# Graph attention and expert layers on one core: the router's logits folded by transposes instead of matmuls, and the second attention layer's message sums taken from messages split in two parts

## The chip, the cores and the metric

One core of a Trainium2 chip runs the whole program in one launch. The metric is the device time of that launch in microseconds (us). Times before: 3738.19, 3734.83 and 3735.45, median 3735.45.

## The reference

20000 nodes with 256 features each. The program computes two graph attention layers over 10000 edges (`src` to `dst`, sorted by `dst`) plus one self loop per node, adds the result to the input, and then a block of eight experts, each with three matrix products, weighted by a softmax router:

```
def gat_conv(x, src, dst, W, a_s, a_d, b, heads, ch):
    h = (x @ W).reshape(-1, heads, ch)
    al_s = jnp.einsum('nhc,hc->nh', h, a_s)
    al_d = jnp.einsum('nhc,hc->nh', h, a_d)
    e = jax.nn.leaky_relu(al_s[src] + al_d[dst], NEG_SLOPE)
    m = jax.ops.segment_max(e, dst, num_segments=N)
    ex = jnp.exp(e - m[dst])
    denom = jax.ops.segment_sum(ex, dst, num_segments=N)
    alpha = ex / denom[dst]
    out = jax.ops.segment_sum(alpha[:, :, None] * h[src], dst, num_segments=N)
    return out.reshape(-1, heads * ch) + b
...
feat = jnp.mean(x, axis=0)
w = jax.nn.softmax(feat @ Wr + br, axis=-1)
h = jnp.einsum('bfd,edh->bfeh', x, W1) + b1
h = jax.nn.relu(_bn(h, g1, be1, m1, v1))
h = jnp.einsum('bfeh,ehk->bfek', h, W2) + b2
h = jax.nn.relu(_bn(h, g2, be2, m2, v2))
y = jnp.einsum('bfeh,ehd->bfed', h, Wo) + bo
return jnp.einsum('bfed,fe->bfd', y, w)
...
x = x + _L0_gnn_ref(_layernorm(x, axis=-1), edge_index, ...)
x = x + _L0_ffn_ref(_layernorm(x, axis=-1)[None], ...)[0]
```

## The kernel before, in words

The nodes go through in "supers" of 512 rows (SUPER = 4 tiles of 128); there are 40, the last of which has one tile. Two stages come first and stay as they are: the first layer's projection, and its aggregation over the sorted edges. The last stage, `phase_experts`, holds the second layer's aggregation and the experts, and every engine runs its own instruction stream there, tied to the others by semaphores alone.

**The order of the work.** `experts(eng, stages, between, gather, norm)` writes one order for all engines. For each super i there are eight steps e, and in each step three slots. In slot 0 TensorE computes the first product of expert e+1 (`first`), in slot 1 the second product of expert e (`second`), in slot 2 the third product of expert e-1 (`third`). Behind each slot comes a piece of the normalisation and routing of super i+1 (`norm`) and a piece of the aggregation of super i+2 (`gather`); both are numbered n = 3e + slot, so n runs from 0 to 23. An engine does in slot n what stands for it there, in that order, and nothing overtakes.

**Exactness.** The experts' products work on numbers split into a high part of type float32r and a low remainder, and add three products (`dense` and `third`): high by high, low by high, high by low. ScalarE makes h and its high part with two activations per 128x512 block (L1209), VectorE the remainder (L1341).

**The router (`norm`).** In slot 7 four float32r matmuls make 16 rows of half logits in `misc` (8 from the high part of the weights, 8 from the low one); ScalarE copies them to `logitT` (16x512). In slot 9 TensorE multiplies each 128 columns of `logitT` by `fold`, a 16x8 matrix of zeros and ones that adds the halves; VectorE adds the bias, takes the maximum, and so on:

```
pe.wait_ge(logitT_ready, i + 1)
for j in range(w):
    ins = nc.tensor.matmul(misc[:, 0, j * NE:(j + 1) * NE], logitT[:, j * P:(j + 1) * P], v["fold"][:],
                           start=True, stop=True)
```

**The aggregation (`gather`).** GpSimd fetches for each tile the rows of the source nodes (`gat`, 258 columns: 256 features and the two attention terms) and of the target nodes (`gad`) by indirect DMA. In slot 8 VectorE builds `sel`, a 0/1 matrix of 128x128 per tile that says which edge goes to which node, and the scores. Slots 11 and 17 find the maximum over each node's edges. In slot 17 VectorE writes `df`; in slot 18 ScalarE takes its exponential `ex` (L1187); in slot 19 VectorE multiplies the gathered rows by it (L1258 to L1261) and signals `msg_ready`. In slots 21 and 23 TensorE sums the messages of two tiles each with `sel` as the stationary operand (L1395, plain float32, `misc[:, t, 0:258]`), and VectorE forms the new rows (L1270 to L1280), which release the second pair and later the next normalisation. The waiting calls are `msg_ready` on TensorE in slot 21 and `x2_ready` in slot 23.

For the first two supers both parts run before the experts start, with nothing else to do. `hold` waits for a semaphore with an instruction of its own and then counts up `waits_passed`; in slot 17 TensorE already uses it.

## Time and profile before

| | before |
|---|---|
| median of 3 runs | 3735.45 us |
| the profiled execution | 3737.77 us |
| its span | 3735.1 us |
| TensorE matmul busy (PE) | 3512.6 us |
| TensorE weight load busy (PEld) | 2987.2 us |
| VectorE busy (DVE) | 2560.8 us |
| ScalarE busy (ACT) | 2149.2 us |
| GpSimd busy (POOL) | 747.9 us |

Busy times overlap. Matmuls are pipelined: a matmul's record lasts longer than the distance to the next one's start, so the cost of a matmul in a stream is that distance, and the chain of waits (the work that ended last, followed back from the end) gives it directly as pieces of elapsed time. In the rows below "x4" is the number of instructions in a piece; "idle" and "<-" name the gap before an instruction and what ended it.

### The profile page before, as it was taken

Reading aid. Unit: us, or ns where it says so; the run is one execution under the profiler, and the core shown is the slowest. Engines: PE = TensorE matmul, PEld = TensorE weight load, DVE = VectorE, ACT = ScalarE, POOL = GpSimd, SP = SyncE. Lnnn points to the kernel's source line nnn. Section 1 sums busy time; section 2 is a strip of 40 time slices with the busy share of each in tenths; the row PEclk is TensorE's granted clock in tenths of the full one; section 3 lists DMA queues with packets and bytes.
Section 4 is the critical chain, followed back from the end, with each engine's and each line's share of the span. In section 5 each row is a group of like instructions: output and inputs, shape, how many; then the busy total and the mean of one; then the engine's idle time right before and its main releaser. Section 6 shows DMA issues by size and latency. Waiting matters only on the chain.

```text
span 3735.1 us, 61631 instructions
## 1 busy us (share of the span) xinstructions
PE 3512.6 (94%) x20023; PEld 2987.2 (80%) x20023; DVE 2560.8 (69%) x6516; ACT 2149.2 (58%) x3525; POOL 747.9 (20%) x793
## 2 busy tenths in 40 slices
PE   7877888749999999999999999999999999999999
PEld 5666766638888888888888888888888888888888
DVE  6546777647667667776776677767677767677675
ACT  2443444416666666666666666666666666666666
POOL 3435333131112111211121112111111211121110
PEclk9998999959999999999999999999999999999999
DMA  7545555321111111111111111111111111111110
GB/s 193 179 160 146 150 151 143 105 61 35 29 37 50 30 29 41 47 29 30 41 46 30 29 48 40 29 30 51 36 30 29 55 33 29 30 56 31 29 24 13
DMA packets 192309, 222.41 MB, mean 60 GB/s; under 512 B 58141, under 2 KB 166515, under 8 KB 191995
## 3 DMA queue, kind: packets, MB, share of 16 engines
q1 hardware_dynamic: 133194, 125.73, 11.9%
q0 software_dynamic: 28800, 85.56, 7.6%
q10 hardware_dynamic: 30000, 7.07, 0.9%
q8 instruction: 180, 2.95, 0.3%
q14 instruction: 135, 1.10, 0.1%
HBM read 154.97 MB, written 63.32 MB: 58 GB/s over the span
## 4 chain that ended last, share of the span: by engine, by line
PE 78%; issue 1%; DVE 1%; POOL 0%; DMA 0%; ACT 0%; ACTq 0%; DVEq 0%; POOLq 0%
PE e_u L1445 48%; PE e_y L1477 24%; PE e_misc L1395 2%; PE e_misc L1420 1%; PE e_misc L1414 1%; PE e_misc L1407 1%; PE e_misc L1434 1%; PE e_misc L1426 0%; POOL e_gat L1163 0%; PE e_misc L1386 0%; POOL e_gad L1163 0%; DMA e_gad<-h_table,e_targets 0%; PE e_misc L1380 0%; PE e_misc L1381 0%; DVE e_xin L1280 0%
## 5 line engine op out<-in xcount | busy, mean ns | idle before, releaser
L1209 ACT ACTIVATE e_h<-e_u,bn_shift,bn_scale 128x512 f32<-128x512 f32 (+1 forms) x1280 | 986.8, 771 | 1066.5 <-PE e_u L1445 1066.4
L1341 DVE TENSOR_TENSOR e_h_lo<-e_h,e_h_hi 128x512 fp32r<-128x512 f32 (+1 forms) x1280 | 920.2, 725 | 800.0 <-ACT e_h_hi L1209 751.8
L1209 ACT ACTIVATE e_h_hi<-e_u,bn_shift,bn_scale 128x512 fp32r<-128x512 f32 (+1 forms) x1280 | 976.0, 762 | 0.0
L1477 PE MATMUL e_y<-Wo_hi,e_h_hi 128*128 128x256 f32 x2512 | 709.4, 282 | 1.0 <-DVE e_acc L1358 1.0
L1477 PE MATMUL e_y<-Wo_lo,e_h_hi 128*128 128x256 f32 x2512 | 701.8, 279 | 0.0
L1477 PE MATMUL e_y<-Wo_hi,e_h_lo 128*128 128x256 f32 x2512 | 700.8, 279 | 0.0
L1358 DVE SCALAR_TENSOR_TENSOR e_acc<-e_y,e_share,e_acc 128x256 f32<-128x256 f32 x1256 | 526.8, 476 | 49.2 <-PE e_y L1477 48.6
L1445 PE MATMUL e_u<-e_z_hi,fW_hi 128*128 128x512 f32 (+1 forms) x1280 | 515.4, 403 | 20.6 <-issue 20.4
L1154 POOL TENSOR_TENSOR e_rstd<-e_vare,eps_half 128x4 f32<-128x4 f32 x40 | 57.1, 1428 | 2280.3 <-DVE e_vare L1296 2280.3
L1445 PE MATMUL e_u<-e_h_hi,fW_hi 128*128 128x512 f32 (+1 forms) x1280 | 513.5, 401 | 0.0
L1445 PE MATMUL e_u<-e_z_lo,fW_hi 128*128 128x512 f32 (+1 forms) x1280 | 503.2, 393 | 0.0
L1445 PE MATMUL e_u<-e_h_lo,fW_hi 128*128 128x512 f32 (+1 forms) x1280 | 503.1, 393 | 0.0
L1445 PE MATMUL e_u<-e_z_hi,fW_lo 128*128 128x512 f32 (+1 forms) x1280 | 502.5, 393 | 0.0
L1445 PE MATMUL e_u<-e_h_hi,fW_lo 128*128 128x512 f32 (+1 forms) x1280 | 502.1, 392 | 0.0
L1477 PEld LDWEIGHTS e_y<-Wo_hi,e_h_hi 128*128 128x128 f32 x2512 | 472.6, 188 | 15.4 <-DVE e_h_lo L1341 1.2
L1477 PEld LDWEIGHTS e_y<-Wo_lo,e_h_hi 128*128 128x128 f32 x2512 | 472.7, 188 | 10.5
L1477 PEld LDWEIGHTS e_y<-Wo_hi,e_h_lo 128*128 128x128 f32 x2512 | 472.3, 188 | 0.0
L1445 PEld LDWEIGHTS e_u<-e_z_hi,fW_hi 128*128 128x128 f32 x1280 | 241.2, 188 | 71.7 <-issue 26.8
L1445 PEld LDWEIGHTS e_u<-e_z_lo,fW_hi 128*128 128x128 f32 x1280 | 241.1, 188 | 56.2
L1445 PEld LDWEIGHTS e_u<-e_h_lo,fW_hi 128*128 128x128 f32 x1280 | 240.6, 188 | 56.4
L1445 PEld LDWEIGHTS e_u<-e_h_hi,fW_lo 128*128 128x128 f32 x1280 | 240.7, 188 | 52.7
L1445 PEld LDWEIGHTS e_u<-e_h_hi,fW_hi 128*128 128x128 f32 x1280 | 240.5, 188 | 52.9
(199 smaller groups left out, 4281.0 us busy)
## 6 DMA issues: line engine op xcount, KB each, us to landing
h_table<-hrow POOLq DMA_DIRECT2D x40, 528.0 KB, 3.8
g_own<-h_table SPq DMA_DIRECT2D x20, 1056.0 KB, 10.3
h_table<-g_res SPq DMA_DIRECT2D x20, 1032.0 KB, 7.5
e_own<-h_table SPq DMA_DIRECT2D x40, 516.0 KB, 3.9
xin<-in_x SPq DMA_DIRECT2D x39, 512.0 KB, 3.7
e_xin<-in_x SPq DMA_DIRECT2D x39, 512.0 KB, 5.0
out<-e_acc SPq DMA_DIRECT2D x39, 512.0 KB, 3.2
stage_fW<-in_L_ffn_W ACTq DMA_DIRECT2D x16, 256.0 KB, 7.5
```

The costliest lines, as they stand in the source:

```text
L1154: nc.gpsimd.tensor_tensor(rstd[:], vare[:], v["eps_half"][:, 0:SUPER], ALU.pow).then_inc(rstd_ready, 1)
L1209: ins = nc.scalar.activation(o[:, c, 0:w], up[l][:, c, 0:w], ACT.Relu, bias=shift[l][:, e, c:c + 1], scale=scale[l][:, e, c:c + 1])
L1341: nc.vector.tensor_tensor(h_lo[l][e % 2][:, c, 0:w], h[l][:, c, 0:w], h_hi[l][e % 2][:, c, 0:w].bitcast(F32), ALU.subtract).then_inc(lo_re ...
L1358: ins = nc.vector.scalar_tensor_tensor(out=acc[b][:, j, :], in0=yp[:, j, :], scalar=share[b][:, j, e:e + 1], in1=acc[b][:, j, :], op0=ALU. ...
L1395: ins = nc.tensor.matmul(misc[:, t, 0:COLS], sel[:, 2 * q + t, :], gat[:, 2 * q + t, :], start=True, stop=True)
L1407: ins = nc.tensor.transpose(misc[:, c, j * P:(j + 1) * P], z[:, j, c * P:(c + 1) * P], ident[:])
L1414: ins = nc.tensor.matmul(misc[0:2 * NE, 0, 0:w * P], ww[:, c, :], zz[:, c, 0:w * P], start=(n_ == 0), stop=(n_ == len(terms) - 1))
L1420: ins = nc.tensor.matmul(misc[:, 0, j * NE:(j + 1) * NE], logitT[:, j * P:(j + 1) * P], v["fold"][:], start=True, stop=True)
L1434: ins = nc.tensor.matmul(both[:, j, :], shareT[:, j * P:(j + 1) * P], v["bo3"][:], start=True, stop=True)
L1445: ins = nc.tensor.matmul(up[l][:, c, 0:w], ww[:, e, k, c * P:(c + 1) * P], rr[:, k, 0:w], start=(n == 0), stop=(n == len(terms) - 1))
L1477: ins = nc.tensor.matmul(yp[:, j, :], hh[:, c, j * P:(j + 1) * P], ww[:, e, c, :], start=(n == 0), stop=(n == len(terms) - 1))
```

## The change

Four things, all in `phase_experts` but for where some buffers live:

1. **Router, slot 9.** The four matmuls with `fold` become four transposes of `logitT`, whose result has 16 columns per tile. VectorE adds the bias to the one half and then, with one more operation, the other half. TensorE's wait becomes a `hold`. `fold` is gone.
2. **Messages, slots 18 and 19.** ScalarE, behind its exponential, waits for its own result and writes `msg_hi`, the rows times `ex` rounded to float32r, with four activations of 128x256. VectorE writes the two extra columns into `both_w`, splits them with a copy and a subtraction, each behind a wait for the operation before it, waits for ScalarE's `msg_hi_ready`, and writes the remainder `msg_lo` over `gat` with four operations of 128x256. Before, it was one operation of 128x1024.
3. **Sums, slots 21 and 23.** `sel` is now float32r, and each tile's sum is two float32r matmuls (`msg_hi`, then `msg_lo`, accumulated) in place of one float32 matmul.
4. **Room.** `tile_base`, `starts_i` and `b1_col` move to the part of the memory that is given back before the last stage.

```diff
@@ act: gather
                 if n == 18:
                     act.wait_ge(df_ready, s + 1)
                     nc.scalar.activation(ex[:], df[:], ACT.Exp).then_inc(ex_ready, 1)
+                    act.wait_ge(ex_ready, s + 1)
+                    wait_count(act, sums_ready, 2 * s)
+                    for j in range(G):
+                        ins = nc.scalar.activation(msg_hi[:, j, 0:D], gat[:, j, 0:D], ACT.Copy, scale=ex[:, 0, j:j + 1])
+                    ins.then_inc(msg_hi_ready, 1)
@@ dve: gather
                 if n == 19:
                     dve.wait_ge(ex_ready, s + 1)
-                    nc.vector.scalar_tensor_tensor(out=gat[:, :, AL_D], in0=ex[:, 1], scalar=-1.0, in1=misc[:, 1, G:2 * G],
+                    nc.vector.scalar_tensor_tensor(out=both_w[:, :, 1], in0=ex[:, 1], scalar=-1.0, in1=misc[:, 1, G:2 * G],
                                                    op0=ALU.add, op1=ALU.mult)
-                    nc.vector.tensor_scalar(gat[:, :, AL_S], ex[:, 0], 1.0, None, ALU.mult)
-                    nc.vector.tensor_tensor(gat[:, :, 0:D], gat[:, :, 0:D], ex[:, 0].unsqueeze(2).broadcast_to([P, G, D]),
-                                            ALU.mult).then_inc(msg_ready, 1)
+                    chain_g.link(nc.vector.tensor_scalar(both_w[:, :, 0], ex[:, 0], 1.0, None, ALU.mult))
+                    chain_g.link(nc.vector.tensor_copy(msg_hi[:, :, D:COLS], both_w[:]))
+                    nc.vector.tensor_tensor(msg_lo[:, :, D:COLS], both_w[:], msg_hi[:, :, D:COLS].bitcast(F32), ALU.subtract)
+                    dve.wait_ge(msg_hi_ready, s + 1)
+                    for j in range(G):
+                        ins = nc.vector.scalar_tensor_tensor(out=msg_lo[:, j, 0:D], in0=gat[:, j, 0:D], scalar=ex[:, 0, j:j + 1],
+                                                             in1=msg_hi[:, j, 0:D].bitcast(F32), op0=ALU.mult, op1=ALU.subtract)
+                    ins.then_inc(msg_ready, 1)
@@ dve: norm
                     dve.wait_ge(logit_ready, i + 1)
-                    lg = misc[:, 0, 0:w * NE].rearrange("p (j e) -> p j e", j=w)
-                    chain.link(nc.vector.tensor_tensor(logit[:, 0:w], lg, v["br_row"][:].unsqueeze(1).broadcast_to([P, w, NE]), ALU.add))
+                    lg = misc[:, 0, 0:w * 2 * NE].rearrange("p (j s e) -> p j s e", j=w, s=2)
+                    chain.link(nc.vector.tensor_tensor(logit[:, 0:w], lg[:, :, 0], v["br_row"][:].unsqueeze(1).broadcast_to([P, w, NE]), ALU.add))
+                    chain.link(nc.vector.tensor_tensor(logit[:, 0:w], logit[:, 0:w], lg[:, :, 1], ALU.add))
@@ pe: gather
                     for t in range(2):
-                        ins = nc.tensor.matmul(misc[:, t, 0:COLS], sel[:, 2 * q + t, :], gat[:, 2 * q + t, :], start=True, stop=True)
+                        for part_of in (msg_hi, msg_lo):
+                            ins = nc.tensor.matmul(misc[:, t, 0:COLS], sel[:, 2 * q + t, :], part_of[:, 2 * q + t, :],
+                                                   start=(part_of is msg_hi), stop=(part_of is msg_lo))
@@ pe: norm
-                    pe.wait_ge(logitT_ready, i + 1)
+                    hold(pe, logitT_ready, i + 1, v["waits_passed"])
                     for j in range(w):
-                        ins = nc.tensor.matmul(misc[:, 0, j * NE:(j + 1) * NE], logitT[:, j * P:(j + 1) * P], v["fold"][:],
-                                               start=True, stop=True)
+                        ins = nc.tensor.transpose(misc[:, 0, j * 2 * NE:(j + 1) * 2 * NE], logitT[:, j * P:(j + 1) * P],
+                                                  ident[0:2 * NE, 0:2 * NE])
```

How the instructions stand now, at three places of the repeated part of the program. The line numbers of the changed program differ from those of the old one (L1209 became L1215, L1341 L1353, L1358 L1370, L1395 L1408, L1445 L1459). "e_gat" as an output is now `msg_lo`, which lies over `gat`.

ScalarE around slot 18, before (e_h and e_h_hi are the activations of the experts' layers; the last four belong to the second product of expert 6):

```order
L1209 ACTIVATE e_h<-e_u,bn_shift,bn_scale 128x512 [waits e_h1_lo_ready,e_u1_ready]
L1209 ACTIVATE e_h_hi<-e_u,bn_shift,bn_scale 128x512
L1186 REGISTER_ALU
L1187 ACTIVATE e_ex<-e_df 128x8 [waits e_df_ready]
L1209 ACTIVATE e_h<-e_u,bn_shift,bn_scale 128x512 [waits e_h2_lo_ready,e_u2_ready]
L1209 ACTIVATE e_h_hi<-e_u,bn_shift,bn_scale 128x512
```

and now:

```order
L1215 ACTIVATE e_h<-e_u,bn_shift,bn_scale 128x512 [waits e_h1_lo_ready,e_u1_ready]
L1215 ACTIVATE e_h_hi<-e_u,bn_shift,bn_scale 128x512
L1187 REGISTER_ALU
L1188 ACTIVATE e_ex<-e_df 128x8 [waits e_df_ready]
L51 REGISTER_ALU [waits e_ex_ready]
L1192 ACTIVATE e_msg_hi<-e_gat,e_ex 128x256 [waits e_sums_ready]
L1192 ACTIVATE e_msg_hi<-e_gat,e_ex 128x256 x3
L1215 ACTIVATE e_h<-e_u,bn_shift,bn_scale 128x512 [waits e_h2_lo_ready,e_u2_ready]
L1215 ACTIVATE e_h_hi<-e_u,bn_shift,bn_scale 128x512
```

A wait for its own exponential and four activations now stand between the exponential and the activations of expert 6's second layer.

VectorE from the remainders of expert 6's second layer through slot 19 to the accumulation of expert 5's result, before:

```order
L1341 TENSOR_TENSOR e_h_lo<-e_h,e_h_hi 128x512 [waits e_h2_hi_ready] x2
L1258 SCALAR_TENSOR_TENSOR e_gat<-e_ex,e_misc 128x4 [waits e_ex_ready]
L1260 TENSOR_SCALAR e_gat<-e_ex 128x4
L1261 TENSOR_TENSOR e_gat<-e_gat,e_ex 128x4x256
L1358 SCALAR_TENSOR_TENSOR e_acc<-e_y,e_share,e_acc 128x256 [waits e_y_taken,e_y_ready,e_acc_ready]
```

and now:

```order
L1353 TENSOR_TENSOR e_h_lo<-e_h,e_h_hi 128x512 [waits e_h2_hi_ready] x2
L1264 SCALAR_TENSOR_TENSOR e_both_w<-e_ex,e_misc 128x4 [waits e_ex_ready]
L1266 TENSOR_SCALAR e_both_w<-e_ex 128x4
L85 REGISTER_ALU
L1267 CAST e_msg_hi<-e_both_w 128x4x2 [waits e_agg_chain]
L85 REGISTER_ALU
L1268 TENSOR_TENSOR e_gat<-e_both_w,e_msg_hi 128x4x2 [waits e_agg_chain]
L1271 SCALAR_TENSOR_TENSOR e_gat<-e_gat,e_ex,e_msg_hi 128x256 [waits e_msg_hi_ready]
L1271 SCALAR_TENSOR_TENSOR e_gat<-e_gat,e_ex,e_msg_hi 128x256 x3
L1370 SCALAR_TENSOR_TENSOR e_acc<-e_y,e_share,e_acc 128x256 [waits e_y_taken,e_y_ready,e_acc_ready]
```

Three operations became eight, two of them behind a wait for VectorE's own last result, and the messages still come behind the remainders of expert 6, which come behind ScalarE.

TensorE around slot 21, now (the old program has two rows of L1395 there, one per tile; a plain float32 matmul is one row here and two instructions in the trace):

```order
L1459 MATMUL e_u<-e_z_lo,fW_hi 128x512
L1408 MATMUL e_misc<-e_msg_hi,e_sel 128x258 [waits e_msg_ready]
L1408 MATMUL e_misc<-e_gat,e_sel 128x258
L1408 MATMUL e_misc<-e_msg_hi,e_sel 128x258
L1408 MATMUL e_misc<-e_gat,e_sel 128x258
L1459 MATMUL e_u<-e_h_hi,fW_hi 128x512 [waits e_h2_hi_ready,e_h1_lo_ready]
```

The wait stays at the head of the sums; the second product of expert 7 is queued behind it.

## Rows read from the trace of the kernel before

**Rows 1.** The page: busy time and share per engine; chain that ended last, by engine

```profile
PE 3512.6 (94%) x20023; PEld 2987.2 (80%) x20023; DVE 2560.8 (69%) x6516; ACT 2149.2 (58%) x3525; POOL 747.9 (20%) x793
PE 78%; issue 1%; DVE 1%; POOL 0%; DMA 0%; ACT 0%; ACTq 0%; DVEq 0%; POOLq 0%
```

**Rows 2.** The chain in order of time, one super: start us, us, what

```profile
2033.32 2.80 PE e_u L1445 x12
2036.12 0.98 PE e_misc L1420 x8
2037.11 2.99 PE e_u L1445 x12
...
2054.76 0.47 PE e_misc L1434 x4
...
2060.82 0.15 PE e_misc L1386
2060.97 0.06 PE e_misc L1387
2061.03 5.79 PE e_u L1445 x24
...
2072.42 0.87 PE e_misc L1395 x4
...
2078.90 0.87 PE e_misc L1395 x4
...
2093.76 0.87 PE e_misc L1407 x8
```

**Rows 3.** Timeline of ScalarE, same super: start us, us, engine line, operation, [idle before]

```profile
2065.40 0.21 ACT L1187 ACTIVATE e_ex<-e_df 128x8 f32<-128x8 f32 x1
2065.50 0.78 ACT L1209 ACTIVATE e_h<-e_u,bn_shift,bn_scale 128x512 f32<-128x512 f32 x1
2066.16 0.78 ACT L1209 ACTIVATE e_h_hi<-e_u,bn_shift,bn_scale 128x512 fp32r<-128x512 f32 x1
...
2071.15 0.78 ACT L1209 ACTIVATE e_h<-e_u,bn_shift,bn_scale 128x512 f32<-128x512 f32 x1 [2.84 <-PE e_u L1445]
```

**Rows 4.** Timeline of VectorE, same super

```profile
2061.72 0.15 DVE L1252 TENSOR_TENSOR e_mx<-e_misc,e_sc 128x4 f32<-128x4 f32 x1
2061.91 0.17 DVE L1253 TENSOR_TENSOR e_df<-e_sc,e_mx 128x8 f32<-128x8 f32 x1
...
2068.95 0.15 DVE L1258 SCALAR_TENSOR_TENSOR e_gat<-e_ex,e_misc 128x4 f32<-128x4 f32 x1
2069.02 0.17 DVE L1260 TENSOR_SCALAR e_gat<-e_ex 128x4 f32<-128x4 f32 x1
2069.09 1.22 DVE L1261 TENSOR_TENSOR e_gat<-e_gat,e_ex 128x1024 f32<-128x1024 f32 x1
2070.22 1.66 DVE L1358 SCALAR_TENSOR_TENSOR e_acc<-e_y,e_share,e_acc 128x256 f32<-128x256 f32 x4
...
2075.97 0.88 DVE L1280 SCALAR_TENSOR_TENSOR e_xin<-e_part,e_wgt,e_xin 128x256 f32<-128x256 f32 x2
```

**Rows 5.** Timeline of TensorE's matmuls at slot 21, same super

```profile
2072.26 1.03 PE L1395 MATMUL e_misc<-e_gat,e_sel 128*128 128x258 f32 x4
```

**Rows 6.** Groups of instructions: shapes, count, busy us, mean ns, idle before

```profile
L1194 ACT ACTIVATE e_z_hi<-e_misc 128x512 fp32r<-128x512 f32 x78 | 42.1, 598 | 17.0 <-PE e_misc L1407 17.0
L385 ACT ACTIVATE zT<-zTp 128x1024 f32<-128x1024 f32 x40 | 40.8, 1023 | 51.0 <-PE zTp L509 50.9
L1209 ACT ACTIVATE e_h<-e_u,bn_shift,bn_scale 128x512 f32<-128x512 f32 x1248 | 972.0, 779 | 1057.0 <-PE e_u L1445 1057.0
L1407 PE MATMUL e_misc<-ident,e_z 128*128 128x128 f32 x314 | 41.7, 276 | 6.9 <-DVE e_z L1300 6.9
```

**Rows 7.** Timeline around the first super's sums, before the experts start

```profile
763.88 1.22 DVE L1261 TENSOR_TENSOR e_gat<-e_gat,e_ex 128x1024 f32<-128x1024 f32 x1
...
765.15 2.09 PE L1395 MATMUL e_misc<-e_gat,e_sel 128*128 128x258 f32 x4 [2.30 <-DVE e_gat L1261]
```

More of the change, by code:

```diff
@@ L137, in gnn_ffn @@
         iota_row = sb(top, "iota_row", [P, TILE])
-        tile_base = sb(top, "tile_base", [P, NT])
         eps_half = sb(top, "eps_half", [P, 16])
@@ L141, in gnn_ffn @@
         place = sb(top, "place", [P, NT])
-        starts_i = sb(top, "starts_i", [1, NT], I32)
         bad = sb(top, "bad", [P, 1])
         bad_i = sb(top, "bad_i", [1, 1], I32)
-        b1_col = sb(top, "b1_col", [P, HID // P])
         b2_row = sb(top, "b2_row", [P, D])
@@ L153, in gnn_ffn @@
         Wr_b = sb(top, "Wr_b", [P, KD, 2 * NE], F32R)
-        fold = sb(top, "fold", [2 * NE, NE])
         br_row = sb(top, "br_row", [P, NE])
@@ L159, in gnn_ffn @@
         with ExitStack() as tables:
+            tile_base = sb(tables, "tile_base", [P, NT])
+            starts_i = sb(tables, "starts_i", [1, NT], I32)
+            b1_col = sb(tables, "b1_col", [P, HID // P])
             W1x = sb(tables, "W1x", [P, KD, W1COLS])
@@ L441, in _ @@
             nc.vector.tensor_tensor(v["Wr_a"][:, :, NE:2 * NE], Wr_sb[:], hi.bitcast(F32), ALU.subtract)
-            nc.vector.tensor_tensor(v["fold"][:], ident[0:2 * NE, 0:NE], ident[0:2 * NE, NE:2 * NE], ALU.add)
             setup.link(nc.vector.tensor_copy(v["bo3"][:], bo_all[:]))
@@ L1008, in phase_experts @@
         own = T("own", [P, G, COLS])
-        sel = T("sel", [P, G, TILE])
+        sel = T("sel", [P, G, TILE], F32R)
         rep = T("rep", [P, G])
@@ L1019, in phase_experts @@
         ex = T("ex", [P, 2, G])
+        msg_hi = T("msg_hi", [P, G, COLS], F32R)
+        msg_lo = gat.bitcast(F32R)
+        both_w = T("both_w", [P, G, 2])
         wgt = T("wgt", [P, 2, 2])
@@ L1046, in phase_experts @@
         (own_loaded, gathered, list_copied, xb_ready, sc_ready, rows_ready, rows_taken, runs_ready, max_ready, df_ready, ex_ready,
-         msg_ready, sums_ready, x2_ready, agg_chain, news_set, clamped) = (
+         msg_hi_ready, msg_ready, sums_ready, x2_ready, agg_chain, news_set, clamped) = (
             S(n) for n in ("own_loaded", "gathered", "list_copied", "xb_ready", "sc_ready", "rows_ready", "rows_taken", "runs_ready",
-                           "max_ready", "df_ready", "ex_ready", "msg_ready", "sums_ready", "x2_ready", "agg_chain", "news_set", "clamped"))
+                           "max_ready", "df_ready", "ex_ready", "msg_hi_ready", "msg_ready", "sums_ready", "x2_ready", "agg_chain", "news_set", "clamped"))
         (var_ready, rstd_ready, z_ready, zT_ready, z_hi_ready, z_lo_ready, logit_ready, exp_in, exp_ready, share_ready,
@@ L1223, in _ @@
         def _(dve):
-            chain = Chain(dve, dve_chain, 8)
-            chain_g = Chain(dve, agg_chain, 12)
+            chain = Chain(dve, dve_chain, 9)
+            chain_g = Chain(dve, agg_chain, 14)
             nc.vector.memset(share3[:].bitcast(F32), 0.0)
```

## Prediction

> **What bounds the kernel now.** The page comes first: TensorE's matmuls are busy for 94% of the span, and the chain of waits lies on TensorE for 78% of it [rows 1]. The rest of the chain is the stages ahead of the experts, which the change leaves alone. Second, the chain in order of time through one super [rows 2]: one piece of TensorE follows the other without a gap. A product of 12 matmuls takes 2.80 us wherever it stands alone. So in this stage a microsecond taken from TensorE's stream is a microsecond of the program, as long as nobody makes TensorE wait. Third, to see who could, the timelines of ScalarE and VectorE around slots 17 to 23 [rows 3, 4], and the place in TensorE's stream where the sums wait for the messages [rows 5].
>
> A difference of 0.2% (about 7.5 us) is what a measurement of this kernel can tell from no change. The profiled execution took 3737.8 us against a median of 3735.45; I work in differences and apply them to the median.
>
> **Sums (slots 21, 23): shorter on TensorE.** A piece for two tiles takes 0.87 us and is four instructions, two per plain float32 matmul of 258 columns [rows 2]. Afterwards it is also four, but of type float32r. The nearest row for these is the bias product L1434: four float32r matmuls of 256 columns in 0.47 us [rows 2], 0.117 each. So 0.87 becomes 0.47, and 0.40 is saved. Of the 80 such pieces 76 lie in the repeated part (38 supers, two each): **minus 30.4 us**.
>
> **Folding (slot 9): shorter on TensorE.** The eight instructions of four float32 matmuls take 0.98 us, and the product behind them takes 2.99 in place of 2.80, since the next weights cannot load under so short a matmul: 1.17 in all [rows 2]. The nearest row for small transposes behind a `hold` is slot 17: 0.15 + 0.06, and 5.79 in place of two times 2.80 behind them, 0.40 for two [rows 2]. That includes what the `hold` costs, since slot 17 has one. Each further transpose is taken at 0.109, from eight of them in 0.87 [rows 2]: 0.40 + 2 x 0.109 = 0.62. Saved: 0.55 in each of 38 supers, **minus 20.9 us**. The extra addition on VectorE (about 0.19 with its wait, like one link in slot 17 [rows 4]) delays the logits; TensorE's next step that needs them comes two slots of 2.80 later [rows 2], so I cost it at nothing. Without that cover it would be 7 us.
>
> [...]
>
> **Messages (slots 18, 19): later than before.** None of this work is on TensorE, but TensorE waits for its end in slot 21, and the change makes it later twice over.
>
> First, ScalarE. Today the exponential starts at 2065.40 and expert 6's activations start 0.10 later, at 2065.50 [rows 3]. Then four scaled copies of 128x256 come between. The price of one: 1024 columns take 1023 ns and 512 take 598, so 0.83 ns a column and 386 ns for 256 columns; the two per-partition operands of L1209 add 779 - 598 = 181, so one adds 90: 476 ns. Neighbours overlap by about 0.10 (0.66 us from start to start at 0.78 each) [rows 3, 6]. That leaves 0.376 a copy; I take 0.39, since their source is another memory than in these rows. With the exponential's own 0.21 and some 0.05 for the wait on it, the activations start at 2065.40 + 0.21 + 0.05 + 4 x 0.39 = 2067.22, **1.72 later**. What is queued behind: expert 6's activations, then VectorE's remainders of expert 6, and behind those, in order, slot 19. ScalarE itself catches up, as it is idle for 2.84 us before its next product [rows 3].
>
> Second, VectorE. Slot 19 takes 1.36 from 2068.95 to 2070.31 today [rows 4]. The new one: 0.07 to the second operation; 0.21 each for two operations behind a wait for the last result (0.17 and 0.04, as L1252 to L1253); 0.07; then four subtractions. Four operations of this shape take 1.66 and two take 0.88, so 0.39 from one to the next and 0.49 for the last [rows 4]: with 0.40, 3 x 0.40 + 0.48. Sum 2.24, **0.88 more**. The wait for ScalarE's copies costs nothing there: VectorE is behind expert 6's activations, and these are behind the copies.
>
> So the messages are ready at 2070.31 + 2.60 = 2072.91. TensorE's sums start 0.05 after that (765.10 to 765.15 in [rows 7]), at 2072.96, but TensorE could have started at 2072.26 [rows 5]. The cover was 1.90 us and the delay is 2.60: **a wait of 0.70 us in each of 38 supers, plus 26.6 us**. That a wait appears at all is the main thing that I forecast besides the two savings.
>
> Its bounds. Below: the per-partition operand costs nothing, 0.29 a copy, and the wait is 0.30 (11 us). Above: neither the copies (0.48) nor the subtractions (0.48) overlap, and the wait is 1.30 (49 us). I stand nearer the lower end, since overlapping is what all rows of these shapes show.
>
> What is late next: the accumulation behind slot 19 moves by 2.60 too, and so, at most, does the end of slot 21's work on VectorE, from 2076.85 [rows 4] to 2079.45. TensorE would ask for it at 2078.74 + 0.70 - 0.40 = 2079.04 (0.16 before the piece of [rows 2], as at slot 21). Between the accumulation's end (2071.88) and 2075.97 VectorE has only two remainders and three tiny operations to do [rows 4], so over a microsecond of that is idle and takes up the delay. I cost it at nothing; at its worst, 0.41 x 38, it is 15 us.
>
> **Ahead of the experts.** The first two supers' aggregation stands bare. There the chain gets longer by about 2.03 us each (copies and subtractions one after the other, 0.05 + 3 x 0.39 + 0.48 + 0.05 + 1.68 from the exponential's end to the messages, in place of 0.05 + 1.36). Its four sums take 2.09 us a pair at a low clock [rows 7], and half of that goes: 4 x 1.04 saved against 4.1 lost. Nothing remains. The moved buffers issue nothing here.
>
> **Sum.** -30.4 - 20.9 + 26.6 = **-24.7 us**: 3713.1 for an execution like the profiled one, 3710.8 on the median. I say 3711. With the wait between 0.30 and 1.30 the case spans 3696 to 3734.
>
> **The rivals.**
>
> - *No wait at all.* The savings come whole, -51.3: **3684**. For it: ScalarE has 42% of its time free [rows 1]. Against: it would need the messages less than 1.90 late, and the copies alone make 1.72. Chance 0.10.
> - *The wait eats everything, or more.* Same place, slot 21. At a wait of 1.35 the gain is nil, and it is slower than can be told from no change from 1.55 on, that is when the messages come 3.45 later; at 1.60 the time is -51.3 + 60.8, **3745**. That takes copies of some 0.50 and subtractions of 0.48 without overlap, and something of the 0.41 in slot 23. For it: each of these was read from another instruction than the one to come. Against: overlap in every row of such shapes [rows 3, 4]. Chance 0.14, of which 0.05 is slower by over 0.2%.
> - *The sums do not get shorter.* A float32r matmul of 258 columns could cost what each of the float32 pair costs now, 0.217, since rows show only 256 and 512 columns for that type. The 30.4 go, the wait stays: -20.9 + 26.6, **3741**. Two columns more should not change it. Chance 0.05.
> - *The transposes do not overlap.* Four at 276 ns [rows 6] and 0.19 behind them make 1.29 against 1.17: the 20.9 turn into +4.6, and the time is **3736**. [...] Chance 0.04.
>
> **How the numbers follow.** The forecast has 0.67. Faster by over 0.2%: 0.65 of it and the first rival's 0.10. Within 0.2%: 0.02 of the forecast, 0.09 of the second rival, 0.02 of the third, 0.04 of the last. Slower: 0.05 and 0.03. The range runs from 3692 to 3737: it leaves out the first rival and what is slower, under 2 in 10 together.
>
> **What would show it.** Right: the sums' pieces at 0.47, the folding at about 0.4 with a product of 2.99 behind, four copies at 0.37 to 0.42 from start to start, and in each super an idle time of about 0.7 us of TensorE before the sums, put down to VectorE's last subtraction; slot 23 without one. Wrong: no such idle time, one above 1.3 us, or one in slot 23 as well; sums that still take 0.87.

## The result and the profile after

The changed kernel takes **3679.56 us** (median of 4 runs, 3677.55 to 3681.99) against 3736.82 for the kernel before in the same comparison (4 runs, 3734.83 to 3739.32): ratio 0.9847, 95% interval 0.983 to 0.9864. That is 57 us faster, where I forecast 25; the time lies below my range (3692 to 3737). The profiled execution took 3678.43 us with a span of 3676.7; the span before was 3735.1, so the two traces differ by 58.4 us.

The page of the kernel after: busy time per engine, TensorE's instruction queue, the chain by engine. The first and last line answer to [rows 1].

```profile
PE 3447.7 (94%) x19866; PEld 2959.8 (80%) x19866; DVE 2595.2 (71%) x6755; ACT 2189.0 (60%) x3685; POOL 744.7 (20%) x793
...
q8 instruction: 36, 0.59, 0.1%
...
PE 67%; ACT 6%; issue 3%; DVE 3%; POOL 0%; DMA 0%; ACTq 0%; DVEq 0%; POOLq 0%
```

ScalarE and VectorE, 0 and 1% of the chain before, now hold 6 and 3% of it, at TensorE's expense: before slot 21 the chain now runs through ScalarE's copies and VectorE's subtractions. Most of the 3% of "issue" are short gaps between those steps. The instruction queue q8 fetched 36 times; the page of the kernel before says

```profile
q8 instruction: 180, 2.95, 0.3%
```

which none of my steps had looked at.

The chain of the kernel after, in order of time, from slot 21 of one super to slot 9 of the next norm (answers to [rows 2]):

```profile
2046.14 1.28 DVE e_gat L1271 x3
2047.42 0.04 issue
2047.46 0.75 PE e_misc L1408 x4
2048.22 2.75 PE e_u L1459 x12
2050.96 2.87 PE e_y L1491 x24
2053.84 0.48 PE e_misc L1408 x4
2054.32 5.46 PE e_u L1459 x24
...
2081.11 2.75 PE e_u L1459 x12
2083.86 0.35 PE e_misc L1434 x4
2084.20 2.95 PE e_u L1459 x12
```

The sums' pieces (L1408) are 0.48 in slot 23 and 0.75 behind the wait in slot 21, from 0.87. The folding is 0.35 with a product of 2.95 behind it, from 0.98 and 2.99. What I had not looked for stands between them: 12 e_u (the experts' first and second products) take 2.74 or 2.75 in place of 2.80, 24 e_y (the third products) take 2.87 in place of 2.80.

TensorE's timeline at slot 21 (answers to [rows 5]) shows the forecast wait; in brackets the idle time and what ended it:

```profile
2046.41 0.39 PE L1459 MATMUL e_u<-e_z_lo,fW_hi 128*128 128x512 f32 x1
2047.46 0.39 PE L1408 MATMUL e_misc<-e_msg_hi,e_sel 128*128 128x258 f32 x1 [0.66 <-DVE e_gat L1271]
```

ScalarE and VectorE in the same super (answers to [rows 3, 4]):

```profile
2039.85 0.20 ACT L1188 ACTIVATE e_ex<-e_df 128x8 f32<-128x8 f32 x1
2040.16 1.71 ACT L1192 ACTIVATE e_msg_hi<-e_gat,e_ex 128x256 fp32r<-128x256 f32 x4
2041.78 0.76 ACT L1215 ACTIVATE e_h<-e_u,bn_shift,bn_scale 128x512 f32<-128x512 f32 x1
```

```profile
2045.18 0.15 DVE L1264 SCALAR_TENSOR_TENSOR e_both_w<-e_ex,e_misc 128x4 f32<-128x4 f32 x1
...
2045.74 1.67 DVE L1271 SCALAR_TENSOR_TENSOR e_gat<-e_gat,e_ex,e_msg_hi 128x256 fp32r<-128x256 f32 x4
```

The activations start 1.93 behind the exponential's start (0.10 before); slot 19 on VectorE takes 2.23 from start to end (1.36 before).

Last, the place where the repeated part goes back to its start (the loop makes 17 passes of two supers each, so it goes back 16 times). The chain of the kernel before there, and its waits (waiting engine and line, releaser: us in total, times, longest):

```profile
2003.66 0.87 PE e_misc L1395 x4
2004.53 1.53 issue
2006.06 5.86 PE e_u L1445 x24
```

```profile
PE e_u L1445 <- issue: 20.4, 16, 1.5
```

"issue" is time in which TensorE waited for nothing that the profile shows. It stood there 16 times, 1.27 us in the mean, and the 24 products behind it took 5.86 in place of 5.60. The kernel after has no such row: it goes back without a pause. Its chain at a return, where the products of 24 follow the sums at once:

```profile
1978.40 2.87 PE e_y L1491 x24
1981.28 0.48 PE e_misc L1408 x4
1981.76 5.46 PE e_u L1459 x24
```

### The profile page after: what moved, and what is told of

The parts are those of the page before. It is cut to its first block, busy times and chain, and to the rows that moved or that the text cites. A ratio compares the mean times of both kernels' runs of the same rounds, so it can differ in the third digit from the quotient of the medians.

```text
span 3676.7 us, 61897 instructions
## 1 busy us (share of the span) xinstructions
PE 3447.7 (94%) x19866; PEld 2959.8 (80%) x19866; DVE 2595.2 (71%) x6755; ACT 2189.0 (60%) x3685; POOL 744.7 (20%) x793
## 4 chain that ended last, share of the span: by engine, by line
PE 67%; ACT 6%; issue 3%; DVE 3%; POOL 0%; DMA 0%; ACTq 0%; DVEq 0%; POOLq 0%
PE e_u L1459 40%; PE e_y L1491 22%; ACT e_h_hi L1215 3%; DVE e_gat L1271 2%; ACT e_msg_hi L1192 1%; ACT e_h L1215 1%; PE e_misc L1408 1%; PE e_misc L1428 1%; PE e_misc L1421 1%; PE e_misc L1448 1%; PE e_misc L1440 0%; PE e_misc L1434 0%; POOL e_gat L1164 0%; DVE e_msg_hi L1267 0%; PE e_misc L1398 0%
## 5 line engine op out<-in xcount | busy, mean ns | idle before, releaser
L1215 ACT ACTIVATE e_h<-e_u,bn_shift,bn_scale 128x512 f32<-128x512 f32 (+1 forms) x1280 | 988.2, 772 | 968.3 <-PE e_u L1459 968.3
L1353 DVE TENSOR_TENSOR e_h_lo<-e_h,e_h_hi 128x512 fp32r<-128x512 f32 (+1 forms) x1280 | 916.7, 729 | 702.9 <-ACT e_h_hi L1215 696.1
L1215 ACT ACTIVATE e_h_hi<-e_u,bn_shift,bn_scale 128x512 fp32r<-128x512 f32 (+1 forms) x1280 | 977.3, 763 | 0.0
L1491 PE MATMUL e_y<-Wo_hi,e_h_lo 128*128 128x256 f32 x2512 | 710.0, 283 | 0.0
L1491 PE MATMUL e_y<-Wo_lo,e_h_hi 128*128 128x256 f32 x2512 | 709.9, 283 | 0.0
L1370 DVE SCALAR_TENSOR_TENSOR e_acc<-e_y,e_share,e_acc 128x256 f32<-128x256 f32 x1256 | 526.9, 476 | 51.2 <-PE e_y L1491 50.4
L1459 PE MATMUL e_u<-e_z_hi,fW_hi 128*128 128x512 f32 (+1 forms) x1280 | 506.1, 395 | 0.1
L1459 PE MATMUL e_u<-e_h_hi,fW_hi 128*128 128x512 f32 (+1 forms) x1280 | 499.1, 390 | 0.0
L1459 PE MATMUL e_u<-e_z_hi,fW_lo 128*128 128x512 f32 (+1 forms) x1280 | 498.6, 390 | 0.0
L1459 PE MATMUL e_u<-e_z_lo,fW_hi 128*128 128x512 f32 (+1 forms) x1280 | 495.9, 387 | 0.0
L1459 PE MATMUL e_u<-e_h_lo,fW_hi 128*128 128x512 f32 (+1 forms) x1280 | 495.3, 387 | 0.0
L1459 PE MATMUL e_u<-e_h_hi,fW_lo 128*128 128x512 f32 (+1 forms) x1280 | 495.0, 387 | 0.0
L1491 PEld LDWEIGHTS e_y<-Wo_hi,e_h_hi 128*128 128x128 f32 x2512 | 480.2, 191 | 13.8 <-DVE e_h_lo L1353 1.2
L1491 PEld LDWEIGHTS e_y<-Wo_lo,e_h_hi 128*128 128x128 f32 x2512 | 480.5, 191 | 9.4
L1491 PEld LDWEIGHTS e_y<-Wo_hi,e_h_lo 128*128 128x128 f32 x2512 | 480.2, 191 | 0.0
L1459 PEld LDWEIGHTS e_u<-e_z_lo,fW_hi 128*128 128x128 f32 x1280 | 241.1, 188 | 52.0
L1459 PEld LDWEIGHTS e_u<-e_h_lo,fW_hi 128*128 128x128 f32 x1280 | 240.4, 188 | 49.4
L1459 PEld LDWEIGHTS e_u<-e_h_hi,fW_hi 128*128 128x128 f32 x1280 | 240.4, 188 | 46.0
L1459 PEld LDWEIGHTS e_u<-e_h_hi,fW_lo 128*128 128x128 f32 x1280 | 240.6, 188 | 45.0
L1459 PEld LDWEIGHTS e_u<-e_z_hi,fW_hi 128*128 128x128 f32 x1280 | 241.8, 189 | 42.7 <-ACT e_h_hi L1215 0.6
```

Source lines behind the costliest of these rows:

```text
L1215: ins = nc.scalar.activation(o[:, c, 0:w], up[l][:, c, 0:w], ACT.Relu, bias=shift[l][:, e, c:c + 1], scale=scale[l][:, e, c:c + 1])
L1353: nc.vector.tensor_tensor(h_lo[l][e % 2][:, c, 0:w], h[l][:, c, 0:w], h_hi[l][e % 2][:, c, 0:w].bitcast(F32), ALU.subtract).then_inc(lo_re ...
L1370: ins = nc.vector.scalar_tensor_tensor(out=acc[b][:, j, :], in0=yp[:, j, :], scalar=share[b][:, j, e:e + 1], in1=acc[b][:, j, :], op0=ALU. ...
L1459: ins = nc.tensor.matmul(up[l][:, c, 0:w], ww[:, e, k, c * P:(c + 1) * P], rr[:, k, 0:w], start=(n == 0), stop=(n == len(terms) - 1))
L1491: ins = nc.tensor.matmul(yp[:, j, :], hh[:, c, j * P:(j + 1) * P], ww[:, e, c, :], start=(n == 0), stop=(n == len(terms) - 1))
```

## The experiments

My theory after the result: three things that I had forecast (sums, folding, a wait), and two that I had not, namely TensorE's pause at the 16 returns gone, and other distances between the experts' matmuls. For each of the last two the question is which property of the change did it. Where the expectations say 18 turns, 16 returns is right.

**One part alone.** First the router's edit in the kernel before (TensorE's lines; VectorE's addition goes with them):

```diff
-                    pe.wait_ge(logitT_ready, i + 1)
+                    hold(pe, logitT_ready, i + 1, v["waits_passed"])
...
-                        ins = nc.tensor.matmul(misc[:, 0, j * NE:(j + 1) * NE], logitT[:, j * P:(j + 1) * P], v["fold"][:],
-                                               start=True, stop=True)
+                        ins = nc.tensor.transpose(misc[:, 0, j * 2 * NE:(j + 1) * 2 * NE], logitT[:, j * P:(j + 1) * P],
+                                                  ident[0:2 * NE, 0:2 * NE])
```

> The kernel before with the router's edit alone (transposes, hold, one addition more); buffers where they were. Theory: this edit saves 0.55 us of TensorE a super, 21 us, and besides takes 14 instructions out of TensorE's repeated part, with which the 1.2 to 1.5 us of 'issue' at the loop's turn go, some 28 us more over 18 turns: 3685 to 3690 us, packets of instruction queue q8 down from 180 to about 36. Rival (the turn has nothing to do with this edit, the whole surplus comes from where the buffers lie): 3714 to 3716 us, q8 at 180. Matmul distances as before in both: 2.80 us for 12 of 512 columns, 2.80 for 24 of 256.

Measured 3688.41 (3686.15 to 3691.22), ratio 0.988 [0.9861, 0.99]; 36 fetches, no issue row at the returns, and the distances of before (2.80 and 2.80):

```profile
q8 instruction: 36, 0.59, 0.1%
```

```profile
1978.63 2.81 PE e_y L1478 x24
1981.43 0.87 PE e_misc L1396 x4
1982.31 5.59 PE e_u L1446 x24
```

So the pause goes with the router's edit and the distances don't. In the code this edit takes 7 instructions a super from TensorE's program (a plain float32 matmul is two passes, each a weight load and a multiply: for the four of L1420 the trace of before has 8 loads and 8 matmuls; 16 become 8, and the hold adds one), so 14 a pass: 1794 become 1780, and the traces have as many rows of TensorE between two returns (1794 from the first return to the second in the kernel before). It also lets the repeated part begin 21 instructions earlier, since the routing of three supers stands ahead of it. The sums' edit leaves the counts as they are.

Then the rest without the router's edit, the same lines of the changed kernel turned back:

```diff
-                    hold(pe, logitT_ready, i + 1, v["waits_passed"])
+                    pe.wait_ge(logitT_ready, i + 1)
...
+                        ins = nc.tensor.matmul(misc[:, 0, j * NE:(j + 1) * NE], logitT[:, j * P:(j + 1) * P], v["fold"][:],
+                                               start=True, stop=True)
```

> The change without the router's edit (messages in two parts, float32r sums, buffers moved; fold's matmuls back). Theory: 30 us saved in the sums, 25 us given back by the wait of 0.66 us before the first pair, some 9 us from shorter matmul distances with the moved buffers, and the loop's turn still stands with 1.2 to 1.5 us: 3718 to 3726 us, q8 at 180. Rival (turn cured by the moved buffers or by the sums): 3690 to 3698 us, q8 at 36.

Measured 3765.37 (3759.22 to 3773.71), ratio 1.0091 [1.0069, 1.0114]: slower than before, where I expected 3718 to 3726. Its waits and its chain at a return:

```profile
PE e_u L1460 <- issue: 30.2, 16, 2.2
PE e_misc L1409 <- DVE e_gat L1273: 29.8, 40, 4.3
```

```profile
2008.33 2.84 PE e_y L1492 x24
2011.18 0.48 PE e_misc L1409 x4
2011.65 1.74 issue
2013.40 5.87 PE e_u L1460 x24
```

The pauses have grown from 20.4 to 30.2 us together, e_y takes 2.84 and e_u stays at 2.80. The sums in front of the return are 0.39 shorter and the pause 0.61 longer; that the time saved there only lengthens the pause fits, but is argued from these rows alone. With the wait's whole price (below) this part of the change was worth less than nothing by itself. The longer e_y products add to that: 0.04 x 8 in each of 40 supers is 13 us.

**What makes TensorE pause at a return.** I lengthened the changed kernel's repeated part back to 1794 instructions, by counting instructions that nobody waits for:

```diff
+                    for _ in range(7):
+                        pe.sem_inc(v["waits_passed"], 1)
```

> The change with seven counting instructions more per super on TensorE, put where it waits for the messages in slot 21 anyway (0.66 us), so that the repeated part has as many instructions as before the change. Theory (length or end of the repeated part decides the loop's turn): an 'issue' piece of 1.2 to 1.6 us per turn is back, q8 near 180, 3704 to 3710 us. Rival (the turn's stall went for another reason): within 3 us of the change's 3680, q8 at 36. If the seven cost time by themselves, the wait in slot 21 grows beyond 0.66 us.

Measured 3717.5 (3708.77 to 3723.44), ratio 0.9951 [0.9932, 0.997]; 181 fetches, and the pause is back, while the waits for the messages stay at 33.5 us, so the counting itself costs nothing there:

```profile
PE e_u L1461 <- issue: 31.8, 16, 2.3
```

What a fetch brings: each is 16384 bytes in the traces (0.59 MB by 36), and over the last 12 fetches of the changed kernel, 3433.0 to 3658.8 us, in the part that is not repeated, the trace has 254 rows of TensorE from one to the next in the mean. The blocks of 256 instructions in the expectations agree with that, and with the run with 256 below, which made one fetch more.

Length or place? The same counting instructions, but once, ahead of the experts, move the repeated part without lengthening it. 41 of them in the changed kernel:

```diff
...
         @block.tensor
         def _(pe):
+            for _ in range(41):
+                pe.sem_inc(v["waits_passed"], 1)
```

> The changed kernel with 41 counting instructions on TensorE ahead of the experts, so that the repeated part keeps its 1780 instructions but begins and ends where that of the longer one (1794) does. Theory (the length of the repeated part decides whether it is fetched anew): 36 fetches on TensorE's instruction queue, no issue piece at the turn, 3677 to 3684. Rival (the place at which it begins or ends among the blocks of 256 instructions decides): 180 fetches, issue pieces of 1.6 to 2.2 us at each of 18 turns, 3703 to 3718.

Measured 3718.53 (3714.99 to 3723.09), ratio 0.9955 [0.994, 0.997]; 180 fetches, `issue: 30.6, 16, 2.2` in its waits. Length alone is refuted. And 221 at the same place in the kernel before:

> The kernel before with 221 counting instructions on TensorE ahead of the experts, so that its repeated part keeps 1794 instructions but ends at the same place within a block of 256 as that of the changed kernel. Theory (length decides): 180 fetches, issue pieces of 1.0 to 1.5 at each turn, 3733 to 3746 with up to 10 us for the counting itself. Rival (place decides): 36 fetches, no issue piece, 1.55 less per turn, 3705 to 3718.

Measured 3799.92 (3788.6 to 3821.25), ratio 1.0183 [1.0141, 1.0225]: neither. 181 fetches, two pauses at each return, and the counting itself stood bare in front of the first super:

```profile
PE e_u L1448 <- issue: 47.1, 32, 2.1
PE e_misc L1383 <- issue: 41.7, 1, 41.7
```

So the 221 in front did not help at the old length: 181 fetches against 180, one more for the instructions added, and none fewer at the returns. Place counts, by the run with 41: 36 fetches became 180 at the same 1780 instructions. That length counts too is not shown. By the rows of TensorE up to a return, the repeated part of 1794 begins 21 rows later than the changed kernel's in the kernel before, 28 in the run with seven a super and 242 in the run with 221, which is 14 short of 256; none begins where the changed kernel's does.

The number of fetches says more. The program once is 36 (the changed kernel has no others), and the other 144 in the kernel before are 9 at each of 16 returns. How many blocks TensorE keeps, no trace shows. Two runs on how far the start may move. 13 instructions in place of the 41, where I expected 180 fetches, 1.6 to 2.2 us at each return and 3703 to 3720 by an estimate of mine of how many blocks stay, which no run shows; the rival, that the border lies between 13 and 41 later, had 36 fetches and 3676 to 3683:

> The changed kernel with 13 counting instructions on TensorE ahead of the experts in place of the 41 of the run before. [...]

Measured 3712.73 (3708.64 to 3718.01), ratio 0.9942 [0.9927, 0.9957]; 117 fetches, that is 36 and 9 x 9:

```profile
PE e_u L1462 <- issue: 24.9, 9, 3.6
```

A start 13 later is already too late, but TensorE pauses at 9 of the 16 returns only, for 2.8 in the mean (24.9 by 9), where I had expected all 16. Why only some passes fetch anew, and how blocks are replaced, stays open. And 256 at the start of the program, one whole block:

```diff
         def _(pe):
+            for _ in range(256):
+                pe.sem_inc(v["waits_passed"], 1)
```

> The changed kernel with 256 counting instructions at the very start of TensorE's program, where it waits for the first stage anyway: the repeated part moves by one whole block. Theory (only the place within a block counts): 37 fetches in all, one more than the 36 of the changed kernel, no issue piece at the returns, 3677 to 3690 with what the counting costs at the start. Rival (any move of the repeated part brings the fetches back, as 41 and 221 did): 180 or more, 3703 to 3730.

37 fetches, one for the 256 added, and no issue row at the returns: a start 256 later does what the changed kernel's does, where 13 and 41 later gave 117 and 180 fetches. So what counts is the place within a block of 256, as far as these four starts show, not how far into the program it lies. The time, 3705.61 (3703.35 to 3713.22), ratio 0.9931 [0.9916, 0.9946], lies above my 3677 to 3690: the counting was not hidden, `PE cnt_p L477 <- issue: 40.3, 1, 40.3` stands at the start of its waits.

**What sets the distances of the experts' matmuls.** The three buffers moved, in the kernel before:

```diff
-        tile_base = sb(top, "tile_base", [P, NT])
...
         with ExitStack() as tables:
+            tile_base = sb(tables, "tile_base", [P, NT])
+            starts_i = sb(tables, "starts_i", [1, NT], I32)
+            b1_col = sb(tables, "b1_col", [P, HID // P])
...
```

> The kernel before with nothing but the three buffers moved, which puts the experts' weights and the blocks of the last stage 1312 bytes lower. Theory (addresses set the distance of matmuls): the chain's pieces of 12 matmuls fall from 2.80 to about 2.74 and those of 24 of 256 columns rise from 2.80 to 2.87, in all 0.2 to 0.4 us a super, 3720 to 3730 us, loop's turn as before. Rival (the distances come from something else in the change): 2.80 and 2.80 as before, 3735 us.

Measured 3735.71 (3726.83 to 3742.68, 10 runs), ratio 1.0002 [0.9989, 1.0015], distances 2.80 and 2.80:

```profile
2003.08 2.79 PE e_u L1445 x12
2005.88 2.81 PE e_y L1477 x24
```

Weights and activations move together there. The same in the changed kernel, all of them 32 bytes further:

```diff
+        spacer = sb(top, "spacer", [P, 8])
         wh = {n: sb(top, f"{n}_hi", [P, NE, KD, FH], F32R) for n in ("fW1", "fW2", "Wo")}
```

> The changed kernel with an unused buffer of 32 bytes a partition ahead of the experts' weights, so that all blocks behind it lie 32 bytes further. Theory (the distances of the experts' matmuls hang on where their operands lie): the pieces of 12 e_u and 24 e_y leave 2.74 and 2.87, for 2.80 and 2.80 as in the kernel before; 16 products of 0.06 more and 8 of 0.07 less, 0.40 in each of 38 supers, 3690 to 3697. Rival (they come from the two parts' sums or the transposes themselves): 2.74 and 2.87 stay, 3677 to 3682.

Measured 3679.41 (3672.91 to 3683.09), ratio 0.9842 [0.9823, 0.9861], distances 2.74 and 2.87, as the rival has it:

```profile
2052.60 2.74 PE e_u L1460 x12
2055.34 2.87 PE e_y L1492 x24
```

Moving everything alike changes nothing. Left was the distance between the two operands' addresses. In the changed kernel the new buffers make it 4128 bytes more (`msg_hi` 4128 and `both_w` 32, less 32 for `fold`), that is 32 more modulo 2048. The 32 alone, in the kernel before:

```diff
         wl = {n: sb(top, f"{n}_lo", [P, NE, KD, FH], F32R) for n in ("fW1", "fW2", "Wo")}
+        spacer = sb(top, "spacer", [P, 8])
```

> The kernel before with nothing but an unused buffer of 32 bytes a partition between the experts' weights and the blocks of the last stage, so that the distances between the weights' and the activations' addresses become those of the changed kernel (1024 bytes modulo 2048 for fW1 and z, 768 for Wo and the second activations, in place of 992 and 736). Theory (these distances set how fast the experts' matmuls follow each other, whatever else the change did): 12 e_u go from 2.80 to 2.74, 24 e_y from 2.80 to 2.87; 16 x 0.06 less and 8 x 0.07 more in each of 40 supers, some 16 us less, 3713 to 3723, with 180 fetches as before. Rival (the distances come from the new sums, transposes or copies beside them): 2.80 and 2.80, 3731 to 3738.

Measured 3722.28 (3715.57 to 3733.05, 10 runs), ratio 0.997 [0.9959, 0.9981], with 180 fetches. Its chain behind a return has the changed kernel's distances:

```profile
2007.24 2.87 PE e_y L1478 x24
2010.11 5.47 PE e_u L1446 x24
```

So 32 unused bytes give 12.5 us, and the distances change without any of the new instructions. The run without the router's edit fits: there `fold` is back, the distance is another 32 bytes more, and 12 e_u and 24 e_y take 2.80 and 2.84. Two further runs, on the version with the later copies (next), tried a simple rule for it. Both lay the blocks out one by one; the second has the spacer ahead of fW1 too and none behind:

```diff
...
+            for n in ("fW1", "fW2", "Wo"):
+                if n == "Wo":
+                    sb(top, f"ahead_{kind}", [P, 8])
+                blocks[n] = sb(top, f"{n}_{kind}", [P, NE, KD, FH], F32R)
+            sb(top, f"behind_{kind}", [P, 8])
...
```

> The version with the later copies (3645.9), with 32 unused bytes a partition ahead of and behind each block of Wo, so that only Wo's distance to the activations changes, back to what it was modulo 64 in the kernel before. Theory (the distance between the addresses of the two operands, modulo 64, sets how fast matmuls follow each other): e_u stays at 2.74 for 12, e_y goes from 2.87 to 2.80 for 24; 0.07 x 8 x 40 supers = 22 us less, 3621 to 3630. Rival (the distances come from something else that the change did): 2.87 stays, 3642 to 3650.

> The version with the later copies, with 32 unused bytes a partition ahead of fW1 and ahead of Wo in both sets, so that only the distance of fW1 and fW2 to the activations changes. Theory (distance of the operands' addresses modulo 64): e_u goes from 2.74 back to 2.80 for 12, e_y stays at 2.87; 0.06 x 16 x 40 = 38 us more, 3679 to 3689. Rival (something else): 2.74 and 2.87 as before, 3642 to 3650.

Measured 3667.17 (3656.85 to 3674.02), ratio 0.9815 [0.9801, 0.983], with 2.79 and 2.84; and 3659.21 (3653.46 to 3669.26), ratio 0.9797 [0.9782, 0.9812], with 2.78 and, mixed, 2.82 and 2.86. Both distances moved in both runs, so a rule modulo 64 for each pair of blocks apart is refuted; the spacers had also moved the low parts and the activations by 64 or 128 bytes. The times follow the distances: for the first, 0.05 x 16 more and 0.03 x 8 less in 40 supers is 22 of the 21.3 us against 3645.9.

**The wait in slot 21.** ScalarE's copies one slot later, behind expert 6's activations:

```diff
+                if n == 19:
                     act.wait_ge(ex_ready, s + 1)
                     wait_count(act, sums_ready, 2 * s)
                     for j in range(G):
```

> The changed kernel with ScalarE's four scaled copies issued one slot later, behind expert 6's activations instead of ahead of them. Theory (the wait of 0.66 us in slot 21 comes from the copies standing ahead of the activations, VectorE's remainders behind those): the activations start 1.6 earlier again, VectorE reaches the subtractions earlier, and the wait falls to 0.1 or less; 0.66 x 38 = 25 us come back, 3652 to 3658. Rival (the messages are late because of their own work, wherever it stands): VectorE waits for the later copies instead, the wait stays at 0.5 or more, 3674 to 3684.

Measured **3645.9** (3641.41 to 3646.92), ratio 0.9754 [0.9738, 0.977]. The wait is gone but for the two supers ahead of the experts (40 times 33.5 in the changed kernel's waits, twice 8.7 here), and both pieces of the sums are 0.48:

```profile
2032.41 2.75 PE e_u L1460 x12
2035.16 0.48 PE e_misc L1409 x4
2035.64 2.76 PE e_u L1460 x12
2038.40 2.87 PE e_y L1492 x24
2041.27 0.48 PE e_misc L1409 x4
```

33.7 us came back where I expected 25. The idle time of 0.66 was not the whole price: the piece behind it takes 0.75 against 0.48, and (0.66 + 0.27) x 38 is 35.

**Putting it together.** With the copies later, and Wo moved against the activations by an existing 32-byte row:

```diff
+        br_row = sb(top, "br_row", [P, NE])
+        wh["Wo"] = sb(top, "Wo_hi", [P, NE, KD, FH], F32R)
+        wl["Wo"] = sb(top, "Wo_lo", [P, NE, KD, FH], F32R)
...
```

> The version with the later copies (3645.9), with the 32-byte row of the router's bias placed between the blocks of fW and those of Wo instead of behind all of them; the activations stay where they are, and only Wo moves against them, to 736 bytes modulo 2048 as in the kernel before. Theory (e_y hangs on the distance of Wo to the activations, and the two runs with spacers changed e_u too because they moved fW's low parts or the activations by 64 and 128): e_u 2.74, e_y 2.80; 0.07 x 8 x 40 = 22 us less, 3620 to 3630. Rival (the distance alone does not set it): e_y stays at 2.84 or more, or e_u rises to 2.78 or more, 3640 to 3668.

Measured **3621.9** (5 runs, 3618.31 to 3626.95), ratio 0.9699 [0.9685, 0.9713]: 2.74 and 2.80, no wait, no pause, the fastest here.

```profile
2030.12 0.48 PE e_misc L1411 x4
2030.60 5.46 PE e_u L1462 x24
2036.06 2.80 PE e_y L1494 x24
```

## Why the prediction was wrong

The sign and the local mechanism were right; the size was not, since two terms of TensorE's own stream were missing. The span's 58.4 us, worked out from the rows:

| term | forecast | from the traces |
| --- | --- | --- |
| sums, 0.87 to 0.48, 76 pieces | -30.4 | -29.6 |
| folding, 1.17 to 0.35 + 0.20, 38 supers | -20.9 | -23.6 |
| wait, 0.66 and 0.27 behind it, 38 supers | +26.6 | +35.3 |
| e_u -0.06 x 16, e_y +0.07 x 8, 40 supers | 0 | -16 |
| 16 returns, 1.27 + 0.26 each | 0 | -24.5 |
| sum | -24.7 | -58.4 |

TensorE's returns lie 148.41 us apart before and 145.10 after, 3.31 less for a pass of two supers; the rows of the table give 3.27 of it. That the sum meets the span to a tenth is more than rows read to 0.01 us can promise. The three terms that I did forecast come to -17.9 alone; the surplus is all in the last two.

- *Sums*: right, 0.48 for 0.47. *Folding*: right, 0.55 for 0.62. That transposes overlap is confirmed: four in 0.35, where the record of one is 215 ns in the mean. Four one behind the other at the 276 ns of a record in [rows 6] would have taken 1.10, and the last rival rested on that. The cause that I gave for the longer product behind (2.99 before, 2.95 now) fits the traces: its first weights load for 0.19 from 2037.04 on before and from 2084.13 on now, within 0.01 of its first matmul's start, while the next load starts 0.24 ahead of its matmul (2037.14 and 2037.38 before); the first matmul's record is 0.50 against 0.40 for the next. No run isolates it.
- *Copies*: activations 1.93 behind the exponential's start against 1.82 by my steps, copies 0.40 from one to the next. *VectorE*: 0.87 more against 0.88. *Wait*: 0.66 against 0.70, in every super, put down to L1271, none in slot 23. But its price was mis-sized: I charged the idle time alone, and the sums behind it lose 0.27 as well. The later copies show the whole, 33.7.
- *Ahead of the experts*: the low clock of [rows 7] is a granted 0.50 from 765.1 to 767.3 us in the trace.
- *The step that failed* is the reading of TensorE's own stream, with which the prediction opens: I wrote that one piece of TensorE follows the other "without a gap" and that a product of 12 takes 2.80 "wherever it stands alone", and carried both into the sum as constants. The window of [rows 2] holds no return of the loop. [Rows 1] had the hint: the "issue 1%" of the chain is 30 us in the trace in which TensorE or another engine waited for nothing that is shown, and 20.4 of them lie at the returns; I did not ask where. An edit that I judged by 0.55 us a super also took 14 instructions out of the repeated part and moved its start by 21, and with these the fetches and pauses at its returns went. That was worth as much again: the router's edit alone gave 45 us of which I had forecast 21.
- *The moved buffers*: I said that they issue nothing, which is true, and took that to mean that they cost nothing. Moving alone does cost nothing; but with the new buffers the weights and the activations came to lie 32 bytes further apart modulo 2048, and by the distances 16 us of the 58 are that (12.5 in the run with the spacer alone).
- The rivals: "no wait at all" gave nearly the time that came (3684), for the wrong reason: the wait was there and the gain came from elsewhere. A time alone would have chosen the wrong story. The signs that I named, on the other hand, came as forecast: they looked at the edited pieces only and could not show what was missing.

## What to carry to other kernels

Before the work inside a loop is costed, the trace should be read once across the loop's return: an "issue" row there and the count of instruction fetches beyond the program's own length (here 180 against 36) say whether the loop is fetched anew, and then a few instructions more or less, inside it or ahead of it, can be worth more than the work that they stand for (here 24.5 us against the folding's 23.6). An added wait costs its idle time and what the first instructions behind it lose (here 0.66 and 0.27 us). Where TensorE is the bound, compare the distance of its main products between two kernels, not only the pieces that were edited: a buffer of 32 bytes changed it here, from 2.80 to 2.74 for 12 e_u and from 2.80 to 2.87 for 24 e_y.

## What the runs showed of the hardware

- A repeated part of 1780 instructions on TensorE was kept over 16 returns when it began where the changed kernel's does (36 fetches) and 256 instructions later (37), and fetched anew at every return when it began 41 later (180); 13 later it was fetched at 9 of 16 (117). At 1794 it was fetched at every return at three other starts, 21, 28 and 242 later (180, 181 and 181); 1794 at a start where 1780 was kept was not tried. A fetch was 16384 bytes. A return that fetched paused TensorE for 1.14 us (the run with the buffers moved) to 2.9 (the 221, in two pauses) in the mean. Where there was one pause, the 24 products behind it took 5.71 to 8.59; at a return that did not fetch they took 5.46 (the kernel after) and 5.59 (the router's edit alone).
- The time from one float32r matmul to the next changed with the distance between the addresses of their two operands: 32 bytes more in the kernel before took 12 e_u from 2.80 to 2.74 and 24 e_y from 2.80 to 2.87, and moving both alike left them as they were. No trace shows an address. The distances are my estimate from the buffers' order and sizes in the kernels, the small ones counted as 32 bytes, and are given modulo 2048; the steps of 32 from row to row don't hang on that count. 4096 more made no difference (2.74 and 2.87 in the changed kernel and in the kernel before with the spacer of 32 bytes).

| kernels | fW1 to z | fW2 to the first activations | 12 e_u | Wo to the second activations | 24 e_y |
| --- | --- | --- | --- | --- | --- |
| before; buffers moved | 992 | 736 | 2.80 | 736 | 2.80 |
| after; all 32 further; spacer in the kernel before | 1024 | 768 | 2.74 | 768 | 2.87 |
| without the router's edit | 1056 | 800 | 2.80 | 800 | 2.84 |
| row ahead of Wo | 1024 | 768 | 2.74 | 736 | 2.80 |

In the two runs with spacers around the blocks of Wo the high and low parts lay at different distances, and 12 e_u took 2.79 and 2.78, 24 e_y 2.84 and 2.82 to 2.86. In e_u the weights are the stationary operand and in e_y the activations are; 768 was the best distance tried for fW2 and the worst for Wo. What in the memory does it was not tried, and the rule stays open.
